# The halving addition of a pair-product kernel takes one half of the products from PSUM, slot by slot

## What was changed

In a HALVED class VectorE no longer multiplies the whole slot into `prod` and adds the two halves of the finished class in one operation of 2,048 elements. In each slot it multiplies the first 16 embedding elements into `prod`, multiplies the other 16 in place in PSUM (a_ps), waits for that on its own semaphore, and adds the PSUM half to `prod`. TensorE then waits for `multiplied` alone.

```diff
             def sums_of(t, k, places, count):
...
-                    if k in HALVED:
-                        pe.wait_ge(added, len(HALVED) * t + HALVED_BEFORE[k] + 1)
-                    else:
-                        pe.wait_ge(multiplied, SLOTS * t + CLASS_END[k] + 1)
+                    pe.wait_ge(multiplied, SLOTS * t + CLASS_END[k] + 1)
...
+                elif k in HALVED:
+
+                    half = EMB // 2
+                    a = a.rearrange("p (j e i) -> p j e i", j=2, e=EMB)
+                    of = vt[:, :, V_A:V_A + BLOCK].unsqueeze(1).broadcast_to([P, 2, EMB, BLOCK])
+                    to = prod[:, BUF_OF[k], 0:half, column:column + 32].rearrange("p e (j i) -> p j e i", j=2)
+                    second = a[:, :, half:EMB, :]
+                    tt(to, a[:, :, 0:half, :], of[:, :, 0:half, :], ALU.mult)
+                    tt(second, second, of[:, :, half:EMB, :], ALU.mult).then_inc(halves_ready, 1)
+                    dve.wait_ge(halves_ready, HALVED_BEFORE[SLOTS] * t + HALVED_BEFORE[s] + 1)
+                    last = tt(to, second, to, ALU.add)
                 elif k < 6:
...
-            def add(n):
-                k = CLASS_OF[n % SLOTS]
-                dve.wait_ge(multiplied, n + 1)
-                halves = prod[:, BUF_OF[k]].rearrange("p (h e) k -> p h (e k)", h=2)
-                tt(halves[:, 0], halves[:, 0], halves[:, 1], ALU.add).then_inc(added, 1)
-
...
                 if 0 <= n < END:
                     multiply(n)
-                    s = n % SLOTS
-                    if CLASS_OF[s] in HALVED and s == CLASS_END[CLASS_OF[s]]:
-                        add(n)
```

More of the change, by code:

```diff
@@ L133, in sums_at @@
     return out
-HALVED_BEFORE = [sum(h < k for h in HALVED) for k in range(CLASSES)]
+HALVED_BEFORE = [sum(CLASS_OF[r] in HALVED for r in range(s)) for s in range(SLOTS + 1)]
 HELD_BEFORE = [4 - CLASSES, 5 - CLASSES, 0, 1, 2, 3, 6 - CLASSES]
@@ L194, in build @@
         multiplied = sem("multiplied")
-        added = sem("added")
+        halves_ready = sem("halves_ready")
         z_summed = sem("z_summed")
```

## The computation

```python
e = stack([tbl_f[ids[:, f]] for f in range(40)], axis=1)        # 2048 x 40 x 32
i, j = np.triu_indices(40, k=1)
z = einsum('bke,kef,bkf->bk', e[:, i, :], W, e[:, j, :])        # 2048 x 780
h = concatenate([z, dense_ctx], axis=1)                          # 2048 x 796
h = maximum(h @ W_top1 + b_top1, 0)                              # 512
h = maximum(h @ W_top2 + b_top2, 0)                              # 256
y = h @ W_top3
```

## Where the time went without the edit

| | |
|---|---|
| time, median of 3 runs (lowest, highest) | 926.01 us (924.0, 926.85) |
| profiled execution, its time / its span | 923.99 us / 922.2 us |
| PE busy | 713.5 us (77%) |
| VectorE (DVE) busy | 632.5 us (69%) |
| ScalarE (ACT) busy | 265.0 us (29%) |
| GpSimd (POOL) busy | 672.1 us (73%), in 640 gather issues |
| one gather issue (L260), min / median / max | 940 / 945 / 2812 ns |
| first and last start of a gather issue | 4.5 us, 868.6 us |
| idle of POOL ahead of L260, ended by "issue" | 193.8 us in 636 gaps |
| chain that ended last | POOL 71%, issue 21%, PE 4%, DMA 2%, DVE 1%, ACT 1% |
| first product of slot 24 (L514), 16 times, mean | 683 ns; first start 104.6 us, last 895.2 us |
| mean granted TensorE clock | 0.933 |

### Its profile

One profiled execution on the slowest core, in us unless ns is written; L12 is line 12 of the kernel. 1 busy time (PEld: TensorE's weight loads), 2 busy tenths in 40 slices (PEclk: granted clock), 3 DMA queues, 4 the chain that ended last, 5 costly groups with the idle time before them and its releaser, 6 DMA issues.

```text
span 922.2 us, 11745 instructions
## 1 busy us (share of the span) xinstructions
PE 713.5 (77%) x4512; PEld 614.5 (67%) x4512; DVE 632.5 (69%) x569; ACT 265.0 (29%) x530; POOL 672.1 (73%) x644
## 2 busy tenths in 40 slices
PE   0156889987799885987679886898759887698887
PEld 0135768876688765876568765787658766687776
DVE  2489887867658595776848676585867758486780
ACT  2543413232221323322132332213222321333201
POOL 6777777777777777777777777777777777777600
PEclk9997989999789998999989997999989998799899
DMA  6784512112121211121121111212111121211100
GB/s 173 180 198 124 155 31 47 35 37 48 24 49 24 48 35 37 36 47 37 23 48 35 37 40 31 48 26 47 35 37 36 38 46 24 48 35 37 33 12 1
DMA packets 70135, 47.94 MB, mean 52 GB/s; under 512 B 15032, under 2 KB 66496, under 8 KB 69952
## 3 DMA queue, kind: packets, MB, share of 16 engines
q1 hardware_dynamic: 49024, 36.59, 15.7%
q0 software_dynamic: 20480, 10.53, 7.5%
q10 hardware_dynamic: 576, 0.07, 0.1%
HBM read 26.15 MB, written 0.01 MB: 28 GB/s over the span
## 4 chain that ended last, share of the span: by engine, by line
POOL 71%; issue 21%; PE 4%; DMA 2%; DVE 1%; ACT 1%; POOLq 0%; ACTq 0%; DVEq 0%
POOL raw L260 71%; PE h_ps L334 1%; DMA raw<-tbl_d,ids_sb 1%; PE z_ps L313 1%; DVE prod L510 1%; PE a_ps L293 1%; PE h_ps L343 0%; DMA ids_sb<-ids_d 0%; PE t_ps L276 0%; DVE prod L524 0%; ACT h_sb L428 0%; ACT vt L404 0%; DVE hl L480 0%; ACT hl L386 0%; POOLq L143 0%
## 5 line engine op out<-in xcount | busy, mean ns | idle before, releaser
L260 POOL DMA_INDIRECT raw<-tbl_d,ids_sb x640 | 671.9, 1050 | 198.7 <-issue 193.8
L293 PE MATMUL a_ps<-w_sb,et 128*128 128x512 f32 (+4 forms) x1152 | 324.3, 394 | 57.8 <-DVE prod L504 27.9
L510 DVE TENSOR_TENSOR prod<-a_ps,vt 128x1024 f32<-128x1024 f32 x256 | 306.0, 1220 | 84.7 <-PE a_ps L293 61.9
L313 PE MATMUL z_ps<-id_sb,prod 128*128 128x128 f32 (+1 forms) x2304 | 328.5, 285 | 0.0
L313 PEld LDWEIGHTS z_ps<-id_sb,prod 128*128 128x128 f32 (+1 forms) x2304 | 284.3, 146 | 32.6 <-issue 4.5
L293 PEld LDWEIGHTS a_ps<-w_sb,et 128*128 128x128 f32 x1152 | 188.8, 209 | 94.4 <-DVE prod L510 40.0
L276 PE MATMUL t_ps<-id_sb,hl 128*128 128x128 f32 x320 | 60.8, 321 | 146.0 <-DVE hl L480 87.5
L504 DVE TENSOR_TENSOR prod<-a_ps,vt 128x896 f32<-128x896 f32 (+1 forms) x128 | 144.7, 1153 | 40.6 <-PE a_ps L293 38.3
L386 ACT ACTIVATE hl<-raw 128x256 fp32r<-128x256 f32 x80 | 33.2, 416 | 477.6 <-DMA raw<-tbl_d,ids_sb 477.6
L276 PEld LDWEIGHTS t_ps<-id_sb,hl 128*128 128x128 f32 x320 | 39.8, 159 | 161.5 <-DVE hl L480 141.3
L480 DVE TENSOR_TENSOR hl<-raw,hl 128x256 fp32r<-128x256 f32 x80 | 33.8, 423 | 119.5 <-ACT hl L386 119.4
(11 more groups left out here) (20 smaller groups left out, 123.5 us busy)
## 6 DMA issues: line engine op xcount, KB each, us to landing
et<-et SPq DMA_DIRECT2D x160, 128.0 KB, 2.6
w_sb<-w_d SPq DMA_DIRECT2D x80, 128.0 KB, 3.2
raw<-tbl_d,ids_sb POOLq DMA_INDIRECT x640, 2.4
w_sb<-w_d SPq DMA_DIRECT2D x20, 112.0 KB, 3.6
w_sb<-w_top_d SPq DMA_DIRECT2D x1, 1792.0 KB, 8.2
w_sb<-w_top_d SPq DMA_DIRECT2D x1, 512.0 KB, 9.8
ids_sb<-ids_d SPq DMA_DIRECT2D x1, 320.0 KB, 3.4
zt<-dense_d SPq DMA_DIRECT2D x8, 16.0 KB
```

Source lines behind the costliest of these rows:

```text
L260: pool.indirect_dma_start(out=raw[:, t % 2, f, :], out_offset=None, in_=tables[f], in_offset=bass.IndirectOffsetOnAxis(ap=ids_sb[:, t, f:f ...
L293: last = mm(a_ps[:, n % 2, column:column + width], et[:, ET_BUF[j // GROUP], j % GROUP, :].bitcast(F32R), w_sb[:, at:at + width].bitcast(F ...
L313: last = mm(z_ps[0:rows, bank, k % 4, :], of, id_sb[:], is_transpose=True, start=e == 0, stop=e == count - 1, skip_group_check=True)
L510: last = tt(prod[:, BUF_OF[k], :, column:column + 32].rearrange("p e (j i) -> p j e i", j=2), a.rearrange("p (j e i) -> p j e i", j=2, e=EMB),
```

## Forecast, written ahead of the run

The prediction took the gathers on POOL to bound the kernel: 926 us, less 62 of gather excess beside the addition, plus 2 behind the last gather, gives 866 us, 8 times in 10 between 852 and 884.

## On the chip

Faster: a run takes 5.8% less time than it did.

The kernel after takes 872.56 us (870.84 to 874.25, 9 runs) beside 926.43 us for the kernel before (922.89 to 930.41, 10 runs of the same session): ratio 0.942, 95% interval 0.9402 to 0.9437. It is 54 us faster. The profiled executions differ by a little less: the span is 871.5 us, 50.7 us less than before.

What follows compares the result with a forecast made beforehand.

Steps and rivals of the forecast that it cites:

- The gathers bound the kernel: Whole kernel: POOL and its issue gaps are 92% of the chain; work runs about 53 us behind the last gather's issue.
- Of 67 us of excess, 62 go with the addition and 5 stay with the splitting of the weights: Gather issues: 67 us over 0.945 us each; removing the SBUF-to-SBUF addition saves about 62, weight splitting at the start keeps 5.
- VectorE's added work is off the path until the last tile: HALVED slots: 2.0 us each, 3.3 us more a tile; 49.5 us a tile just fits under 50 us for 40 gathers.
- 2 us more behind the last gather: End of the kernel: the two HALVED classes behind the last gather add 2 us.
- The way to a slower kernel: HALVED slots: in-place PSUM operation or wait far dearer, 3.2 us a slot, about 1,090 us; slower by over 0.3% given 0.05.
- The milder case named beside it: HALVED slots: at 2.3 us a slot the kernel would merely take 880 us.

## Review

### Why the prediction was right in direction and range, and where its sizes were off

The forecast was 866 us (852 to 884), faster; measured were 872.56. The main cause of the gain is shown: while VectorE ran the halving addition with both operands in SBUF, the gather issues on GpSimd, which set the kernel's pace, stood still. An experiment kept 48 additions of 2.29 us at the same place and moved one operand of each from SBUF to PSUM: the kernel went from 928.69 to 866.32 us and its gather issues from 675.0 to 615.1 us. In the changed kernel the gather issues fell from 671.9 to 616.7 us. The mechanism was forecast rightly. Two terms of the sum were too favourable: of the 62 us of gather time 55.2 came, and of the 2 us behind the last gather 2.8. With these in their place the sum is 926 - 55.2 + 2.8 = 873.6 us.

Point by point:

- *The gathers bound the kernel.* They did and do: POOL and its issue gaps are 92% of the chain before and 88% after, and every kernel's time followed the start of its last gather, but for the last stretch. The table has the time (median of the runs) and, from the profiled execution, the busy time of the gather issues, what of it is over 640 x 0.945 = 604.8 us (the excess), the last gather's start, and the rest of the span. "The report" is VectorE's signal to TensorE that a slot is done:

| kernel | time us | gather issues us | excess us | last start us | rest us |
|---|---|---|---|---|---|
| before | 926.4 | 671.9 | 67.1 | 868.6 | 53.6 |
| long addition, both operands in SBUF, ahead of the report | 928.7 | 675.0 | 70.2 | 871.8 | 54.8 |
| same, one operand in PSUM | 866.3 | 615.1 | 10.3 | 813.6 | 55.0 |
| changed kernel, second product put in SBUF | 890.3 | 636.6 | 31.8 | 834.9 | 54.9 |
| changed kernel | 872.6 | 616.7 | 11.9 | 815.1 | 56.4 |
| before, addition left out | 861.3 | 613.6 | 8.8 | 812.1 | 48.4 |

The Trainium skill, page "SBUF — State Buffer", section "Who interferes with whom", states that a VectorE instruction with two SBUF inputs contends with a GpSimd instruction that reads SBUF, and that one with at most one SBUF input, outside the 2-port perf modes, doesn't. These runs agree, with gathers that read their row numbers from SBUF (ids_sb): 2.14 us for a gather under the addition with both inputs in SBUF, 0.95 with one in PSUM.

- *Of 67 us of excess, 62 go with the addition and 5 stay with the splitting of the weights.* This term was mis-sized. The excess fell by 55.2 us, not 62, and 11.9 were left, not 5. By the operation under which each gather starts, the excess of the kernel before was 59.7 us beside the additions (46 gathers held), 6.4 beside the splitting of the weights (12 held) and 1.5 beside the splitting of the gathered fields (hl, 12 held). After, the first is gone, the second is 10.2 us (17 held) and the third 2.1 (11 held). So the addition was worth 2.3 us less than 62, the fields' splitting, which also reads SBUF twice, had been left out, and both splittings grew. Most of what is left lies at the start, where VectorE subtracts the weights' high part. Four of its timeline rows in the kernel after:

```profile
66.97 1.22 DVE L472 TENSOR_TENSOR w_sb<-w_sb 64x1024 fp32r<-64x1024 f32 x1
...
67.25 1.75 POOL L260 DMA_INDIRECT raw<-tbl_d,ids_sb  x1 [0.30 <-issue]
...
70.28 1.22 DVE L472 TENSOR_TENSOR w_sb<-w_sb 64x1024 fp32r<-64x1024 f32 x1
...
70.56 1.75 POOL L260 DMA_INDIRECT raw<-tbl_d,ids_sb  x1 [0.30 <-issue]
```

Slot after slot a gather starts about 0.27 us into a subtraction and ends 0.81 us after it. In the kernel before some of the same subtractions fell the other way, 0.16 us after a gather's start:

```profile
64.45 0.94 POOL L260 DMA_INDIRECT raw<-tbl_d,ids_sb  x1 [0.30 <-issue]
64.61 1.22 DVE L475 TENSOR_TENSOR w_sb<-w_sb 64x1024 fp32r<-64x1024 f32 x1
```

So some 4 us of the gain were given back beside the subtractions of the weights, by another beat of the same two engines.

- *VectorE's added work is off the path until the last tile.* It was: the kernel before with its addition left out has 137 us less VectorE work than the changed kernel, and its last gather starts only 3.0 us earlier. But the size was off: a slot of three operations on 512 elements takes 1.94 us, not 2.0, and slot 24 of tile 1 comes 46.3 us after that of tile 0 (106.6, 152.9), not the 49.5 that were forecast; before it was 46.2. The work fell into waits: VectorE's idle time ahead of the products of slots 0 to 23 sank from 125 us (84.7 + 18.8 + 21.7) to 102 us (41.9 + 24.4 + 13.1 + 22.5).

- *2 us more behind the last gather.* 2.8 were measured, and they are the difference of two changes. The last gather of the kernel before was itself held by an addition, so ScalarE's copy of its fields began 3.76 us after its start, and begins 2.38 us after it now (817.43 - 815.05): 1.4 us less. From that copy to the end it takes 54.0 instead of 49.8 us: 4.2 us more. The rows of before:

```profile
868.62 2.43 POOL L260 DMA_INDIRECT raw<-tbl_d,ids_sb  x1 [0.30 <-issue]
...
872.38 0.42 ACT L386 ACTIVATE hl<-raw 128x256 fp32r<-128x256 f32 x1 [7.04 <-DMA raw<-tbl_d,ids_sb]
872.83 0.43 DVE L480 TENSOR_TENSOR hl<-raw,hl 128x256 fp32r<-128x256 f32 x1 [0.33 <-ACT hl L386]
```

The path there is not the one that was thought of either. The chain of the kernel after (start, duration, what) leaves the gathers at 805.06, eight issues before the last, and goes on in VectorE:

```profile
803.81 0.94 POOL raw L260
804.75 0.30 issue
805.06 3.49 DMA raw<-tbl_d,ids_sb
...
809.02 0.44 DVE hl L477
...
810.66 0.69 DVE prod L512
811.35 0.62 DVE a_ps L513
...
811.99 0.69 DVE prod L515
```

The last group of fields is ready for VectorE at 817.85 us (ScalarE's copy starts at 817.43 and takes 0.42), and VectorE, still busy with the slots before it, takes it 4.4 us later, at 822.25:

```profile
817.43 0.42 ACT L383 ACTIVATE hl<-raw 128x256 fp32r<-128x256 f32 x1 [4.77 <-DMA raw<-tbl_d,ids_sb]
...
821.64 0.69 DVE L515 TENSOR_TENSOR prod<-a_ps,prod 128x512 f32<-128x512 f32 x1
822.25 0.41 DVE L477 TENSOR_TENSOR hl<-raw,hl 128x256 fp32r<-128x256 f32 x1
```

Before, this step followed at once (872.38 + 0.42, and 872.83). In the last tile VectorE's work lengthens the end: in the kernel before with its addition left out the step also follows at once, and the rest of the span is 48.4 us, 8.0 less than in the changed kernel.

- *The way to a slower kernel: 3.2 us a slot, from a dear product in PSUM or a dear wait.* It did not come: a slot takes 1.94 us. The product written in place in PSUM takes 689 ns where the one written to SBUF takes 683, and the wait ahead of the addition 6.6 us in 192 slots, 0.03 us each. The milder case named beside it, 880 us at 2.3 us a slot, does not follow from the sum that gave 1,090 us: 46 us a tile, less three classes of 6.9 and with 12 slots of 2.3 in their place, is 52.9 us a tile. From the first start of slot 24 (104.6 us) over 15 tiles, and with 27 us behind the last, that is 104.6 + 15 x 52.9 + 27 = 925 us, no gain at all. No run tried a slot of that length.

### What to carry to other kernels

When one group of instructions has a median far under its mean, look in the timeline at what runs beside the long ones: here 48 additions on an engine that was not the bottleneck held 46 issues of the bottleneck by 59.7 us in all. If that is a VectorE operation with two SBUF inputs beside gathers issued by GpSimd, let one input stay in PSUM, even at the price of more VectorE work (32 us of busy time here), or make the operations short. Then check the last stretch by itself, where the work behind the gathers is no longer hidden.

### What the runs showed of the hardware

- Whether a gather is held depends on the order of the starts. One that starts 0.11 or 0.16 us ahead of the VectorE operation takes 0.94 to 0.95 us; one that starts 0.14, 0.27 or 0.97 us into it ends 0.81 to 0.82 us after it. Over the six traces, 417 gathers start 40 ns or more inside a VectorE operation with two SBUF inputs, and 416 of them end, within 12 ns, at the later of two times: 0.945 us after their own start, or 0.82 us after the operation's end. Of 636 gathers that start ahead of such an operation and reach into it, none takes more than 0.96 us. Apart from the first gather of each execution (1.08 us), no gather without such an operation beside it takes more than 1.0 us, also under operations that read PSUM.
- The hold in the other direction was small wherever it showed. Where a gather starts 1 to 35 ns inside the VectorE operation (12 times in the six traces), the gather goes free and the operation takes 0.03 to 0.07 us longer. Two rows of the kernel before, in which both start at 96.97 us and the addition takes 2.33 instead of 2.29 us:

```profile
96.97 2.33 DVE L524 TENSOR_TENSOR prod<-prod 128x2048 f32<-128x2048 f32 x1
96.97 0.95 POOL L260 DMA_INDIRECT raw<-tbl_d,ids_sb  x1 [0.30 <-issue]
```

  The addition that started 0.11 us behind a gather kept its 0.69 us. The same page of the Trainium skill, section "Summary: rules for kernel authors", states that of a VectorE instruction with two SBUF inputs and a GpSimd instruction that reads SBUF, the second one to issue fully blocks until the first finishes. These rows agree for the gather that starts second, and not for the VectorE operation that does: it runs beside the rest of the gather. Here the measurement decides.
- The blocked gather shows nothing in the idle column, and VectorE shows nothing either: the long addition took 2,293 ns with both operands in SBUF and 2,287 ns with one in PSUM. Only the gathers' duration tells of it.
- The collisions keep a beat: the weight subtractions at 66.97 and 70.28 us are 3.31 us apart, and one free and one held gather with their gaps take 0.94 + 0.30 + 1.75 + 0.30 = 3.29 us, so the next hit comes at nearly the same phase. The number of hits can't be had from busy shares alone. That the beat is what raised the excess beside these subtractions by 4 us was not tried by a run.
